# An eighth table held on chip: seven tables and 19 gathers per tile become eight and 18, on 128 partitions instead of 125

## The chip, the cores and the metric

The kernel runs on one core of one Trainium2 chip. The metric is the device time of one execution in microseconds, the median of the runs. The core's engines work through instruction queues of their own and meet at semaphores: TensorE (PE in the profile; PEld is its weight load, which overlaps the matmuls), VectorE (DVE), ScalarE (ACT), GpSimd (POOL, which here issues the indirect gathers) and SyncE (SP, which issues the plain DMAs).

## What is computed

A recommendation tower for a batch of 2048. For each sample 26 rows are looked up in 26 tables of 128 columns. One table has 125000 rows, nine have 12500, ten have 1250 and six have 1000. The 26 rows and the dense vector are multiplied pairwise, and three layers follow.

```python
e = jnp.stack([tbl_0[ids[:, 0]], ..., tbl_25[ids[:, 25]]], axis=1)          # 2048 x 26 x 128
sd = jnp.einsum('bfd,bd->bf', e, dense)
ss = jnp.einsum('bfd,bgd->bfg', e, e)
z = jnp.concatenate([dense, sd, ss[:, iu, ju]], axis=1)                     # iu < ju: 325 pairs
h = jnp.concatenate([z, dense], axis=1)
h = jnp.maximum(h @ W_top1 + b_top1, 0.0)                                   # 607 -> 512
h = jnp.maximum(h @ W_top2 + b_top2, 0.0)                                   # 512 -> 256
y = h @ W_top3                                                              # 256 -> 1
```

## The kernel before

The batch is cut into 16 tiles of 128 samples, and the tiles are taken in 8 pairs; q = 0 or 1 is the tile within a pair. The instruction order of each engine is written out by hand (STAGES, FIRST and LAST_STAGES say in which order). Pair 0 and pair 7 are written out, pairs 1 to 6 are one pass each of a loop (`pe.Fori`, L703).

**Two ways to a row.** 19 of the 26 tables are gathered: POOL issues one indirect DMA for each table and tile (L302), which puts 128 rows into a slot of `rows[q]`. There are two such buffers, one for each q. PE turns the 20 slots (dense and 19) by transposes, in five groups of four (`turn`, L573), and ACT moves each group from PSUM into `emb[q]` (L341). The other seven tables (PICKED, six of 1000 rows and one of 1250) are held in SBUF. They are loaded once as `raw` (L267, SP), 125 partitions with 8 or 10 rows each, and split into a rounded part `high` (ACT, L407) and the rest `low` (DVE, L506). `raw` has three buffers (RAWS), so SP's load of table k waits until the `low` of table k - 3 is done.

**A look-up of held tables** is made for the two tiles of a pair at once, 256 columns. PE spreads the ids over the partitions (`spread`, L545, into `psI`, four matmuls for two tables), DVE compares them with the row numbers (`mark`, L457, into `hot`, one instruction for each table, as many columns as the table has chunks times 256), and PE multiplies (`look`, L561): one matmul for each chunk of 125 rows, once with `high` and once with `low`. The seven tables form four looks: look 0, 1 and 2 have two tables of 8 chunks, look 3 has one table of 10 chunks. `hot` has two buffers and `psI` one. The semaphore `hot_ready` goes up at the last compare of a look, and `look` waits for it.

**The order on PE.** `step(pair, 0)` turns the tile's five groups, with layers 2 and 3 of an earlier tile between them, then does `products` of that tile (L603). `step(pair, 1)` does the same for the second tile, and in it the four looks of the *next* pair: look 0, turn 0, layer 2, turn 1, turn 2, layer 3, look 1, turn 3, look 2, look 3, turn 4. The spread of look 3 stands just before look 2, and DVE's `mark` of look 3 answers to it.

**What POOL and SP wait for.** SP loads ids and dense rows of a tile (L256, L257) when all five groups of the same q of the pair before are turned. POOL begins a tile's gathers when its ids are there, and each group when the same group of the tile two before is turned.

**The beginning** follows FIRST: look 0, turn 0, turn 1, look 1, turn 2, look 2, look 3, turn 3, turn 4 of pair 0. ACT takes `high` of a table at the place that SPLIT_BEFORE names, DVE takes `low` of a look's tables behind that look's marks. SP issues the weights (L269 to L274) behind the last table.

Of the kernel before, what the change touches and what calls it, by code (L numbers as in the profile page):

```python
# [26 lines left out]
F32 = mybir.dt.float32  # L27
# [3 lines left out]
ALU = mybir.AluOpType  # L31
# [5 lines left out]
VOCAB = [125000, 1000, 1250, 1250, 12500, 1250, 12500, 1000, 12500, 12500, 1000, 12500, 1250,  # L37
         12500, 12500, 12500, 1250, 1000, 1250, 1250, 1000, 1250, 1000, 1250, 1250, 1250]


NP = 7
PICKED = sorted(range(NF), key=lambda f: (VOCAB[f], f))[:NP]
KR = 125
CHS = [VOCAB[f] // KR for f in PICKED]
assert all(VOCAB[f] % KR == 0 and VOCAB[f] <= 2048 for f in PICKED)
GATHERED = [f for f in range(NF) if f not in PICKED]
NV = NF + 1

VECTORS = [NF] + GATHERED + PICKED
NR = 1 + len(GATHERED)  # L50
SLOT = 32
P = 128
TILES = BATCH // P
PAIRS_OF_TILES = TILES // 2
H1, H2 = 512, 256
M1, M2 = H1 // P, H2 // P

# [11 lines left out]

LOOK = [list(range(k, min(k + 2, NP))) for k in range(0, NP, 2)]  # L70
LOOKS = len(LOOK)
LOOK_CH = max(sum(CHS[k] for k in ks) for ks in LOOK)
HOTS = 2
# [13 lines left out]

FIRST = [("look", 0), ("turn", 0), ("turn", 1), ("look", 1), ("turn", 2), ("look", 2), ("look", 3),
         ("turn", 3), ("turn", 4)]
SPLIT_BEFORE = {("look", 0): [0, 1, 2, 3], ("turn", 0): [4], ("look", 1): [5], ("look", 2): [6]}  # L90
assert sum(SPLIT_BEFORE.values(), []) == list(range(NP))
RAWS = 3
PASSAGE = [(q, kind, g) for q in range(2) for stage in STAGES[q] for kind, g in stage]
BANK = {x: n % TBANKS for n, x in enumerate(PASSAGE)}

# [4 lines left out]
QUADS = 4  # L100
PER_QUAD = P // QUADS
PER_BANK = PER_QUAD // GRAM_BANKS
# [15 lines left out]
def build(nc, dense, ids, ids_picked, tables, w1_pairs, w1_dense, b1, w2, b2, w3, out):  # L118
    with ExitStack() as ctx:
# [6 lines left out]

        ident = sb("ident", [P, P])
        w1p = sb("w1p", [KP, KT, H1])
        w1d = sb("w1d", [D, 2, H1])
        w1x = sb("w1x", [D, H1])  # L130
        w2s = sb("w2s", [P, M1, H2])
        w3s = sb("w3s", [P, M2])
        b1s = sb("b1s", [P, M1])
# [7 lines left out]

        raw = [sb(f"raw{j}", [KR, max(CHS), D]) for j in range(RAWS)]
        high = [sb(f"high{k}", [KR, CHS[k], D], F32R) for k in range(NP)]
        low = [sb(f"low{k}", [KR, CHS[k], D], F32R) for k in range(NP)]

        row_i = {ch: sb(f"row_i{ch}", [KR, ch], I32) for ch in sorted(set(CHS))}
        row_f = {ch: sb(f"row_f{ch}", [KR, ch]) for ch in sorted(set(CHS))}
        ids_int = sb("ids_int", [P, TILES * NP], I32)
        ids_h = sb("ids_h", [P, 2 * NP], F16)
        ident_h = sb("ident_h", [P, P], F16)  # L150
        hot = [sb(f"hot{r}", [KR, LOOK_CH, 2 * P], F32R) for r in range(HOTS)]
# [10 lines left out]
        psT = [ctx.enter_context(nc.psum_tensor(f"psT{b}", [P, GROUP, P], F32)) for b in range(TBANKS)]  # L162
# [21 lines left out]
        gathered = [[sem(f"gathered{q}_{g}") for g in range(NG)] for q in range(2)]  # L184
        raw_loaded = [sem(f"raw_loaded{j}") for j in range(RAWS)]
        high_ready = sem("high_ready")
        low_ready = sem("low_ready")
        ident_h_ready = sem("ident_h_ready")
        rows_numbered = sem("rows_numbered")
# [58 lines left out]
        @block.sync  # L248
        def _(sp):
            def load(pair, q, fresh):  # L250
                if not fresh:


                    sp.wait_ge(transposed, 2 * NG * pair + (NG * q - NG))
                at = bass.ds((2 * pair + q) * P, P)
                sp.dma_start(idx[q][:, :], ids[at, :]).then_inc(ids_loaded[q], 16)  # L256
                sp.dma_start(rows[q][:, 0, :], dense[at, :]).then_inc(dense_loaded[q], 16)  # L257

            sp.dma_start(ids_int[:, :], ids_picked).then_inc(picks_loaded, 16)
            load(0, 0, True)  # L260
            for k, f in enumerate(PICKED):
                if k == 2:
                    load(0, 1, True)
                if k >= RAWS:

                    sp.wait_ge(low_ready, k + 1 - RAWS)
                sp.dma_start(raw[k % RAWS][:, 0:CHS[k], :],  # L267
                             tables[f].rearrange("(p c) d -> p c d", c=CHS[k])).then_inc(raw_loaded[k % RAWS], 16)
            sp.dma_start(w1d[:, :, :], w1_dense).then_inc(consts_loaded, 16)  # L269
            sp.dma_start(w1p[:, :, :], w1_pairs).then_inc(consts_loaded, 16)  # L270
            sp.dma_start(b1s[:, :], b1).then_inc(consts_loaded, 16)
            sp.dma_start(w2s[:, :, :], w2).then_inc(consts_loaded, 16)
            sp.dma_start(b2s[:, :], b2).then_inc(consts_loaded, 16)
            sp.dma_start(w3s[:, :], w3).then_inc(consts_loaded, 16)  # L274
            with sp.Fori(1, PAIRS_OF_TILES) as pair:
                load(pair, 0, False)
                load(pair, 1, False)

        @block.gpsimd
        def _(pool):  # L280
            nc.gpsimd.memset(ident[:, :], 0.0).then_inc(ident_zeroed, 1)
            pool.wait_ge(ident_zeroed, 1)
            nc.gpsimd.affine_select(out=ident[:, :], in_=ident[:, :], compare_op=ALU.not_equal, fill=1.0,
                                    base=0, pattern=[[-1, P]], channel_multiplier=1).then_inc(ident_ready, 1)
            for ch in row_i:
                nc.gpsimd.iota(row_i[ch][:, :], pattern=[[1, ch]], base=0,
                               channel_multiplier=ch).then_inc(rows_numbered, 1)

            freed = pool.alloc_register("freed")

            def gather(pair, q, fresh):
                pool.wait_ge(ids_loaded[q], 16 * pair + 16)
                for g, slots in enumerate(GROUPS):
                    if not fresh:


                        pool.wait_ge(transposed, freed)
                        pool.reg_add(freed, freed, 1)
                    for s in slots:
                        if s > 0:  # L300
                            f = VECTORS[s]
                            pool.indirect_dma_start(  # L302
                                out=rows[q][:, s, :], out_offset=None, in_=tables[f],
                                in_offset=bass.IndirectOffsetOnAxis(ap=idx[q][:, f:f + 1], axis=0),
                            ).then_inc(gathered[q][g], 16)

            gather(0, 0, True)
            gather(0, 1, True)
            pool.reg_mov(freed, 1)
            with pool.Fori(1, PAIRS_OF_TILES) as pair:  # L310
                gather(pair, 0, False)
                gather(pair, 1, False)

        @block.scalar
        def _(act):
# [87 lines left out]

            for kind, g in FIRST:
                for k in SPLIT_BEFORE.get((kind, g), []):
                    act.wait_ge(raw_loaded[k % RAWS], 16 * (k // RAWS + 1))
                    nc.scalar.copy(high[k][:, :, :], raw[k % RAWS][:, 0:CHS[k], :]).then_inc(high_ready, 1)  # L407
                if kind == "look":
                    move_look(0, g, True)
                else:  # L410
                    move_turn(0, 0, g, True)
# [27 lines left out]
        def _(dve):  # L439
# [52 lines left out]
                nc.vector.memset(emb[q][:, :, NV:SLOT], 0.0).then_inc(pads_zeroed, 1)  # L492
            dve.wait_ge(ident_ready, 1)
            nc.vector.tensor_copy(ident_h[:, :], ident[:, :]).then_inc(ident_h_ready, 1)
            dve.wait_ge(rows_numbered, len(row_i))
            for ch in row_i:
                nc.vector.tensor_copy(row_f[ch][:, :], row_i[ch][:, :]).then_inc(row_f_ready, 1)
            dve.wait_ge(row_f_ready, len(row_i))
# [2 lines left out]
            for g in range(LOOKS):  # L501
                mark(0, g, True)
                for k in LOOK[g]:

                    dve.wait_ge(high_ready, k + 1)
                    nc.vector.tensor_tensor(low[k][:, :, :], raw[k % RAWS][:, 0:CHS[k], :],  # L506
                                            high[k][:, :, :].bitcast(F32), ALU.subtract).then_inc(low_ready, 1)

            def step(pair, q, fresh, looks):

# [23 lines left out]
        def _(pe):  # L534
# [15 lines left out]
            def look(pair, g, fresh):  # L550


                pe.wait_ge(hot_ready, LOOKS * pair + (g + 1))
                at = 0
                for j, k in enumerate(LOOK[g]):
                    if fresh:

                        pe.wait_ge(low_ready, k + 1)
                    parts = [(part, c) for part in (high[k], low[k]) for c in range(CHS[k])]
                    for m, (part, c) in enumerate(parts):  # L560
                        last = nc.tensor.matmul(psT[BANK[1, "look", g]][:, 2 * j:2 * j + 2, :], part[:, c, :],  # L561
                                                hot[g % HOTS][:, at + c, :],
                                                start=(m == 0), stop=(m == len(parts) - 1))
                    at += CHS[k]
                last.then_inc(looked_up, 1)
# [199 lines left out]
```

## Time and profile before

| | |
|---|---|
| runs | 419.36, 420.84, 421.07 us (median 420.84) |
| profiled execution, span | 419.8 us |
| busy | PE 341.1, PEld 319.3, DVE 201.1, ACT 112.2, POOL 296.8 us |
| mean granted clock of TensorE | 0.914 of full speed |

The median of the runs lies 1.0 us above the span of the profiled execution. Busy times are sums over engines that overlap. A row of the timeline gives the start, the length and the instructions merged into it, and in brackets how long the engine sat idle before and what ended that. Matmuls are pipelined, so the pace of one kind is read from the starts of two rows, not from a row's length.

### The profile page before, as it was taken

To read this page: it belongs to the slowest core of one execution; us is meant where nothing else is said; L and a number is where in the kernel's file an instruction comes from. 1 tells how busy PE (TensorE), PEld (TensorE's weight loads), DVE (VectorE), ACT (ScalarE), POOL (GpSimd) and SP (SyncE) were. 2 spreads that over 40 slices of the span, in tenths; PEclk is the share of its full clock that TensorE was granted. 3 is DMA by queue.
4 is the path that set the end of the run, shared out by engine and by line. 5 is a ranking of instruction groups with operands and counts; after the bars stand their busy time and mean duration, and the time that the engine had idled before them with its cause. 6 is when DMAs were issued, how large, how long until landed. Compare 5 with 4: busy or idle time off the path is not lost.

```text
span 419.8 us, 14492 instructions
## 1 busy us (share of the span) xinstructions
PE 341.1 (81%) x6336; PEld 319.3 (76%) x6336; DVE 201.1 (48%) x133; ACT 112.2 (27%) x296; POOL 296.8 (71%) x312
## 2 busy tenths in 40 slices
PE   1718577998994899849999399975999589999977
PEld 0707567988993899748999399975899479998866
DVE  5673287256724377043670448512692437704320
ACT  2131211342321413214233123221323141333413
POOL 6777777477777777777777777767777777777700
PEclk9969896999998699987999689995999979999989
DMA  5467321112122221222212222122212122121100
GB/s 117 153 191 186 116 61 52 47 48 63 55 61 55 61 59 56 61 55 62 57 50 67 56 59 59 52 56 55 65 52 65 50 59 61 50 61 53 53 9 2
DMA packets 16340, 27.84 MB, mean 66 GB/s; under 512 B 8096, under 2 KB 10160, under 8 KB 16272
## 3 DMA queue, kind: packets, MB, share of 16 engines
q0 software_dynamic: 9728, 19.94, 17.4%
q1 hardware_dynamic: 6512, 6.81, 5.6%
q8 instruction: 64, 1.05, 1.1%
q14 instruction: 4, 0.03, 0.0%
q10 hardware_dynamic: 32, 0.01, 0.0%
HBM read 26.73 MB, written 0.01 MB: 64 GB/s over the span
## 4 chain that ended last, share of the span: by engine, by line
PE 70%; issue 13%; DMA 9%; POOL 3%; DVE 2%; ACT 2%; ACTq 0%; SPq 0%; POOLq 0%
PE psT L561 24%; PE psG L603 12%; PE psH L635 10%; PE psT L573 9%; DMA raw<-tbl 9%; PE psF L648 8%; POOL rows L302 3%; PE psH L626 3%; PE psF L656 2%; PE psI L545 1%; DVE low L506 1%; PE psF L616 1%; ACT high L407 1%; DVE hot L457 1%; DMA rows<-tbl,idx 1%
## 5 line engine op out<-in xcount | busy, mean ns | idle before, releaser
L302 POOL DMA_INDIRECT rows<-tbl,idx x304 | 295.9, 973 | 100.6 <-issue 88.7
L457 DVE TENSOR_TENSOR hot<-psI,row_f 125x2048 fp32r<-125x2048 f32 (+1 forms) x56 | 130.2, 2361 | 77.9 <-PE psI L545 70.4
L480 DVE STREAM_TRANSPOSE gram<-psG 128x864 f32<-128x864 f32 (+1 forms) x32 | 42.9, 1423 | 106.0 <-PE psG L603 106.0
L561 PE MATMUL psT<-hot,high 125*128 125x256 f32 x464 | 70.3, 297 | 19.0 <-ACT xT L347 9.4
L573 PE MATMUL psT<-ident,rows 128*128 128x128 f32 x320 | 53.7, 303 | 36.3 <-issue 34.5
L561 PEld LDWEIGHTS psT<-hot,high 125*128 125x128 f32 x464 | 62.3, 200 | 21.4 <-ACT xT L347 9.5
L573 PEld LDWEIGHTS psT<-ident,rows 128*128 128x128 f32 x320 | 40.8, 156 | 40.7 <-issue 39.2
L561 PE MATMUL psT<-hot,low 125*128 125x256 f32 x464 | 67.3, 290 | 0.0
L603 PE MATMUL psG<-emb 128*32 128x27 f32 x4096 | 55.5, 196 | 9.6 <-issue 5.5
L341 ACT COPY emb<-psT 128x512 f32<-128x512 f32 x80 | 46.2, 591 | 63.9 <-PE psT L573 62.0
L561 PEld LDWEIGHTS psT<-hot,low 125*128 125x128 f32 x464 | 62.4, 200 | 0.0
L603 PEld LDWEIGHTS psG<-emb 128*32 128x32 f32 x4096 | 46.2, 109 | 19.2 <-issue 14.5
L635 PE MATMUL psH<-feat,w1p 117*128 117x128 f32 x372 | 47.5, 285 | 0.0
L635 PEld LDWEIGHTS psH<-feat,w1p 117*128 117x128 f32 x372 | 44.4, 198 | 0.8 <-ACT feat L361 0.3
L330 ACT COPY emb<-psT 128x256 f32<-128x256 f32 (+1 forms) x32 | 12.3, 383 | 105.5 <-PE psT L561 105.5
L648 PE MATMUL psF<-h,w2s 128*128 128x128 f32 x256 | 39.8, 320 | 0.0
L648 PEld LDWEIGHTS psF<-h,w2s 128*128 128x128 f32 x256 | 38.4, 237 | 0.3 <-ACT h L371 0.2
L371 ACT ACTIVATE h<-psH,b1s 128x128 f32<-128x128 f32 x62 | 17.8, 369 | 64.1 <-PE psH L635 64.1
L545 PE MATMUL psI<-ident_h,ids_h 128*125 128x128 f16 x112 | 12.8, 235 | 11.2 <-DVE hot L457 8.2
L545 PEld LDWEIGHTS psI<-ident_h,ids_h 128*125 128x125 f16 x112 | 11.3, 148 | 11.7 <-DVE hot L457 8.6
L379 ACT ACTIVATE h<-psF,b2s 128x128 f32<-128x128 f32 x32 | 10.0, 363 | 30.4 <-PE psF L648 30.4
L506 DVE TENSOR_TENSOR low<-raw,high 125x1024 fp32r<-125x1024 f32 (+1 forms) x7 | 8.8, 1259 | 18.0 <-ACT high L407 18.0
(34 smaller groups left out, 123.0 us busy)
## 6 DMA issues: line engine op xcount, KB each, us to landing
rows<-tbl,idx POOLq DMA_INDIRECT x304, 2.5
raw<-tbl SPq DMA_DIRECT2D x6, 500.0 KB
rows<-dense SPq DMA_DIRECT2D x16, 64.0 KB
w1p<-w_pairs SPq DMA_DIRECT2D x1, 702.0 KB
raw<-tbl SPq DMA_DIRECT2D x1, 625.0 KB
w1d<-w_dense SPq DMA_DIRECT2D x1, 512.0 KB
w2s<-w SPq DMA_DIRECT2D x1, 512.0 KB
idx<-ids SPq DMA_DIRECT2D x16, 13.0 KB
```

The costliest lines, as they stand in the source:

```text
L302: pool.indirect_dma_start(out=rows[q][:, s, :], out_offset=None, in_=tables[f], in_offset=bass.IndirectOffsetOnAxis(ap=idx[q][:, f:f + 1], ...
L341: last = nc.scalar.copy(emb[q][:, :, slots[0]:slots[-1] + 1], bank[:, 0:len(slots), :].rearrange("d s b -> d b s"))
L371: nc.scalar.activation(h1[:, m, :], where[m], ACT.Relu, bias=b1s[:, m:m + 1]).then_inc(h1_ready, 1)
L457: last = nc.vector.tensor_tensor(hot[g % HOTS][:, at:at + ch, :], psI[0:KR, j, :].unsqueeze(1).broadcast_to([KR, ch, 2 * P]), row_f[ch][:, ...
L480: nc.vector.transpose(dst, src).then_inc(gram_turned, 1)
L506: nc.vector.tensor_tensor(low[k][:, :, :], raw[k % RAWS][:, 0:CHS[k], :], high[k][:, :, :].bitcast(F32), ALU.subtract).then_inc(low_ready, 1)
L545: last = nc.tensor.matmul(psI[0:KR, j, t * P:(t + 1) * P], ids_h[:, at:at + 1].broadcast_to([P, KR]), ident_h[:, :], start=True, stop=True)
L561: last = nc.tensor.matmul(psT[BANK[1, "look", g]][:, 2 * j:2 * j + 2, :], part[:, c, :], hot[g % HOTS][:, at + c, :], start=(m == 0), stop ...
L573: last = nc.tensor.transpose(psT[BANK[q, "turn", g]][:, j, :], rows[q][:, s, :], ident[:, :])
L603: last = nc.tensor.matmul(psG[c * SLOT:(c + 1) * SLOT, bank, g * NV:(g + 1) * NV], emb[q][:, b, :], emb[q][:, b, 0:NV], start=True, stop=True)
L635: last = nc.tensor.matmul(where[m], w1p[:, k, m * P:(m + 1) * P], feat[:, k, :], start=False, stop=(done is not None and m == ms[-1] and k ...
L648: last = nc.tensor.matmul(psH2[:, m, :], w2s[:, k, m * P:(m + 1) * P], h1[:, k, :], start=(k == 0), stop=(k == M1 - 1))
```

## The change

Eight tables are held, the six of 1000 rows and two of 1250, and 18 are gathered, so a tile has 19 slots to turn (groups of 4, 4, 4, 4, 3). Look 3 now has two tables of 10 chunks. A held table lies on 128 partitions: its whole part (7 or 9 rows on each partition) and, in one more chunk, the rest (104 or 98 rows). The number of chunks is the same as before, 8 for 1000 rows and 10 for 1250. Each table is loaded by two DMAs and split by two instructions on ACT and on DVE. `raw` has two buffers instead of three, so the load of table k waits for the `low` of table k - 2. The row numbers are made by two instructions for each kind of table.

```diff
-NP = 7
+NP = 8
-KR = 125
-CHS = [VOCAB[f] // KR for f in PICKED]
+KR = P = 128
+FULL = [VOCAB[f] // KR for f in PICKED]
+TAIL = [VOCAB[f] % KR for f in PICKED]
+CHS = [FULL[k] + 1 for k in range(NP)]
...
-SPLIT_BEFORE = {("look", 0): [0, 1, 2, 3], ("turn", 0): [4], ("look", 1): [5], ("look", 2): [6]}
+SPLIT_BEFORE = {("look", 0): [0, 1, 2, 3], ("turn", 0): [4], ("look", 1): [5], ("look", 2): [6], ("look", 3): [7]}
-RAWS = 3
+RAWS = 2
...
-                sp.dma_start(raw[k % RAWS][:, 0:CHS[k], :],
-                             tables[f].rearrange("(p c) d -> p c d", c=CHS[k])).then_inc(raw_loaded[k % RAWS], 16)
+                whole = KR * FULL[k]
+                sp.dma_start(raw[k % RAWS][:, 0:FULL[k], :],
+                             tables[f][0:whole, :].rearrange("(p c) d -> p c d", c=FULL[k])).then_inc(raw_loaded[k % RAWS], 16)
+                sp.dma_start(raw[k % RAWS][0:TAIL[k], FULL[k], :],
+                             tables[f][whole:VOCAB[f], :]).then_inc(raw_loaded[k % RAWS], 16)
...
-                    act.wait_ge(raw_loaded[k % RAWS], 16 * (k // RAWS + 1))
-                    nc.scalar.copy(high[k][:, :, :], raw[k % RAWS][:, 0:CHS[k], :]).then_inc(high_ready, 1)
+                    act.wait_ge(raw_loaded[k % RAWS], 32 * (k // RAWS + 1))
+                    nc.scalar.copy(high[k][:, 0:FULL[k], :], raw[k % RAWS][:, 0:FULL[k], :])
+                    nc.scalar.copy(high[k][0:TAIL[k], FULL[k], :],
+                                   raw[k % RAWS][0:TAIL[k], FULL[k], :]).then_inc(high_ready, 1)
...
+                        kr = KR if c < FULL[k] else TAIL[k]
-                        last = nc.tensor.matmul(psT[BANK[1, "look", g]][:, 2 * j:2 * j + 2, :], part[:, c, :],
-                                                hot[g % HOTS][:, at + c, :],
+                        last = nc.tensor.matmul(psT[BANK[1, "look", g]][:, 2 * j:2 * j + 2, :], part[0:kr, c, :],
+                                                hot[g % HOTS][0:kr, at + c, :],
                                                 start=(m == 0), stop=(m == len(parts) - 1))
```

What stands on PE in the loop, in `step(pair, 1)`, from the spread of look 3 to the last turn, before (high4 to high6 are the parts of tables 4 to 6, hot0 and hot1 the two buffers of one-hot columns, psT0 to psT2 the PSUM banks):

```order
L545 MATMUL psI<-ident_h,ids_h 125x128 x2
L583 REGISTER_ALU
L561 MATMUL psT2<-hot0,high4 128x256 x8
L561 MATMUL psT2<-hot0,low4 128x256 x8
L561 MATMUL psT2<-hot0,high5 128x256 x8
L561 MATMUL psT2<-hot0,low5 128x256 x8
L583 REGISTER_ALU
L553 REGISTER_ALU
L561 MATMUL psT0<-hot1,high6 128x256 x10
L561 MATMUL psT0<-hot1,low6 128x256 x10
L583 REGISTER_ALU
L573 MATMUL psT1<-ident,rows1 128x128 x4
```

And the same stretch after:

```order
L557 MATMUL psI<-ident_h,ids_h 128x128 x4
L596 REGISTER_ALU
L574 MATMUL psT2<-hot0,high4 128x256 x8
L574 MATMUL psT2<-hot0,low4 128x256 x8
L574 MATMUL psT2<-hot0,high5 128x256 x8
L574 MATMUL psT2<-hot0,low5 128x256 x8
L596 REGISTER_ALU
L565 REGISTER_ALU
L574 MATMUL psT0<-hot1,high6 128x256 x10
L574 MATMUL psT0<-hot1,low6 128x256 x10
L574 MATMUL psT0<-hot1,high7 128x256 x10
L574 MATMUL psT0<-hot1,low7 128x256 x10
L596 REGISTER_ALU
L586 MATMUL psT1<-ident,rows1 128x128 x3
```

Twenty matmuls (high7 and low7) and two spreads are new in this place; one transpose is gone.

On DVE the marks of looks 2 and 3 stand in the loop's second half, behind the copy of the first tile's products, before:

```order
L488 COPY packed<-gram 128x351
L450 REGISTER_ALU
L457 TENSOR_TENSOR hot<-psI,row_f 125x2048 x2
L450 REGISTER_ALU
L457 TENSOR_TENSOR hot<-psI,row_f 125x2560
L474 REGISTER_ALU
```

and after:

```order
L497 COPY packed<-gram 128x351
L459 REGISTER_ALU
L466 TENSOR_TENSOR hot<-psI,row_f 128x2048 x2
L459 REGISTER_ALU
L466 TENSOR_TENSOR hot<-psI,row_f 128x2560 x2
L483 REGISTER_ALU
```

The mark of look 3 is now two instructions of 2560 columns; nothing else in the place moved.

## Rows read from the trace of the kernel before

**Rows 1.** The page: busy times, and the chain that ended last, by engine.

```profile
PE 341.1 (81%) x6336; PEld 319.3 (76%) x6336; DVE 201.1 (48%) x133; ACT 112.2 (27%) x296; POOL 296.8 (71%) x312
PE 70%; issue 13%; DMA 9%; POOL 3%; DVE 2%; ACT 2%; ACTq 0%; SPq 0%; POOLq 0%
```

**Rows 2.** The waits, POOL's gathers: who for whom, total us, times, longest.

```profile
POOL rows L302 <- issue: 88.7, 291, 0.3
POOL rows L302 <- DMA idx<-ids: 10.1, 7, 4.0
```

**Rows 3.** Timeline of POOL: start, length, instruction, idle before and its releaser.

```profile
276.79 0.94 POOL L302 DMA_INDIRECT rows<-tbl,idx  x1 [1.70 <-DMA idx<-ids]
```

**Rows 4.** Timeline of SP's queue: loads of the second tile's ids.

```profile
81.24 0.33 SPq L256 DMA_DIRECT2D idx<-ids  x1
...
274.33 0.33 SPq L256 DMA_DIRECT2D idx<-ids  x1
...
371.12 0.33 SPq L256 DMA_DIRECT2D idx<-ids  x1
```

**Rows 5.** Timeline of PE where the loop goes back.

```profile
180.86 1.85 PE L603 MATMUL psG<-emb 128*32 128x27 f32 x128
187.30 0.68 PE L573 MATMUL psT<-ident,rows 128*128 128x128 f32 x2 [4.59 <-issue]
189.83 1.44 PE L573 MATMUL psT<-ident,rows 128*128 128x128 f32 x6 [1.85 <-issue]
```

**Rows 6.** Timeline of all engines, the stretch of looks 2 and 3.

```profile
164.82 0.28 PE L545 MATMUL psI<-ident_h,ids_h 128*125 128x128 f16 x2
...
164.90 1.18 PE L561 MATMUL psT<-hot,high 125*128 125x256 f32 x8
...
165.13 2.82 DVE L457 TENSOR_TENSOR hot<-psI,row_f 125x2560 fp32r<-125x2560 f32 x1 [2.08 <-PE psI L545]
...
168.74 1.34 PE L561 MATMUL psT<-hot,high 125*128 125x256 f32 x10
...
171.09 0.60 PE L573 MATMUL psT<-ident,rows 128*128 128x128 f32 x4
...
171.53 1.06 PE L626 MATMUL psH<-xT,w1x 128*128 128x128 f32 x8
```

**Rows 7.** The chain that ended last: loads of the first and of the last table.

```profile
2.15 7.06 DMA raw<-tbl
...
26.09 17.51 DMA raw<-tbl
```

**Rows 8.** Timeline of ACT, the beginning: the second table's high part.

```profile
13.99 1.04 ACT L407 CAST high<-raw 125x1024 fp32r<-125x1024 f32 x1 [3.72 <-DMA raw<-tbl]
```

**Rows 9.** Windows of the beginning: last three columns are PEclk, DMA share, GB/s.

```profile
20.00:22.00 2.00, 1.20 (x13) 1.04 (x11) 1.82 (x2) 0.14 (x1) 1.70 (x2) 1.00 0.47 168
...
32.00:34.00 2.00, 2.00 (x12) 2.00 (x12) 0.00 (x0) 0.00 (x0) 1.39 (x3) 0.61 1.06 218
```

**Rows 10.** Groups of instructions, forms kept apart: busy us, mean ns, idle before.

```profile
L457 DVE TENSOR_TENSOR hot<-psI,row_f 125x2048 fp32r<-125x2048 f32 x48 | 107.6, 2284 | 61.5 <-PE psI L545 54.0 <-issue 7.5
...
L506 DVE TENSOR_TENSOR low<-raw,high 125x1024 fp32r<-125x1024 f32 x6 | 7.3, 1220 | 14.4 <-ACT high L407 14.4
```

**Rows 11.** Timeline of PE, the beginning: look 2, look 3 and the turns behind it.

```profile
38.49 1.22 PE L561 MATMUL psT<-hot,high 125*128 125x256 f32 x8 [2.00 <-ACT emb L341]
...
46.56 1.92 PE L561 MATMUL psT<-hot,high 125*128 125x256 f32 x10 [4.01 <-DVE low L506]
...
51.18 1.09 PE L573 MATMUL psT<-ident,rows 128*128 128x128 f32 x8 [0.57 <-ACT side L332]
```

**Rows 12.** Timeline of PE, the last turn of the last tile.

```profile
399.81 0.63 PE L573 MATMUL psT<-ident,rows 128*128 128x128 f32 x4 [1.11 <-DMA rows<-tbl,idx]
```

**Rows 13.** Timeline of PE, layer 1 behind a short wait and without one.

```profile
176.35 4.58 PE L635 MATMUL psH<-feat,w1p 117*128 117x128 f32 x24
...
199.69 2.94 PE L635 MATMUL psH<-feat,w1p 117*128 117x128 f32 x24
```

More of the change, by code:

```diff
@@ L38 @@
          12500, 12500, 12500, 1250, 1000, 1250, 1250, 1000, 1250, 1000, 1250, 1250, 1250]
-NP = 7
+NP = 8
 PICKED = sorted(range(NF), key=lambda f: (VOCAB[f], f))[:NP]
-KR = 125
-CHS = [VOCAB[f] // KR for f in PICKED]
-assert all(VOCAB[f] % KR == 0 and VOCAB[f] <= 2048 for f in PICKED)
+KR = P = 128
+FULL = [VOCAB[f] // KR for f in PICKED]
+TAIL = [VOCAB[f] % KR for f in PICKED]
+CHS = [FULL[k] + 1 for k in range(NP)]
+assert all(TAIL) and all(VOCAB[f] <= 2048 for f in PICKED)
 GATHERED = [f for f in range(NF) if f not in PICKED]
@@ L51 @@
 SLOT = 32
-P = 128
 TILES = BATCH // P
@@ L285, in _ @@
             for ch in row_i:
-                nc.gpsimd.iota(row_i[ch][:, :], pattern=[[1, ch]], base=0,
-                               channel_multiplier=ch).then_inc(rows_numbered, 1)
+                nc.gpsimd.iota(row_i[ch][:, 0:ch - 1], pattern=[[1, ch - 1]], base=0,
+                               channel_multiplier=ch - 1).then_inc(rows_numbered, 1)
+                nc.gpsimd.iota(row_i[ch][:, ch - 1:ch], pattern=[[1, 1]], base=KR * (ch - 1),
+                               channel_multiplier=1).then_inc(rows_numbered, 1)
             freed = pool.alloc_register("freed")
@@ L494, in _ @@
             nc.vector.tensor_copy(ident_h[:, :], ident[:, :]).then_inc(ident_h_ready, 1)
-            dve.wait_ge(rows_numbered, len(row_i))
+            dve.wait_ge(rows_numbered, 2 * len(row_i))
             for ch in row_i:
@@ L505, in _ @@
                     dve.wait_ge(high_ready, k + 1)
-                    nc.vector.tensor_tensor(low[k][:, :, :], raw[k % RAWS][:, 0:CHS[k], :],
-                                            high[k][:, :, :].bitcast(F32), ALU.subtract).then_inc(low_ready, 1)
+                    nc.vector.tensor_tensor(low[k][:, 0:FULL[k], :], raw[k % RAWS][:, 0:FULL[k], :],
+                                            high[k][:, 0:FULL[k], :].bitcast(F32), ALU.subtract)
+                    nc.vector.tensor_tensor(low[k][0:TAIL[k], FULL[k], :], raw[k % RAWS][0:TAIL[k], FULL[k], :],
+                                            high[k][0:TAIL[k], FULL[k], :].bitcast(F32),
+                                            ALU.subtract).then_inc(low_ready, 1)
             def step(pair, q, fresh, looks):
```

## The prediction

> **What bounds the kernel now.** The page comes first. PE is busiest, POOL next, and the chain that ended last lies on PE for 70% [rows 1]. Busy shares alone don't decide here: a gather costs POOL 0.94 us and 0.30 us of issue behind it, and it does this 291 times without a wait [rows 2], so POOL is never far from full. The question is who waits for whom, and the timelines answer it. POOL's only long waits are for ids, 10.1 us in 7 places [rows 2]. The one at 276.79 ended 2.5 us after SP issued the ids at 274.33 [rows 3, 4], and SP issues the second tile's ids when PE has turned all five groups of that tile's predecessor. So in the later pairs POOL stands still because PE is late. PE, the other way round, has one large wait in each loop pass, 4.59 and then 1.85 us [rows 5]. Between the two stand the second and third of the four transposes of one `turn`, where the program has no semaphore at all, and the place is the one behind the loop's backward branch. No gather can be what it waits for; it is the cost of going back, and it stays. From SP's loads at 81.24 to 371.12 there are six pairs, 48.3 us each [rows 4]; POOL alone would need 38 x 1.24 = 47.1 us for its gathers. The two are close, PE is the slower, and what is added to PE in this stretch is added to the time.
>
> **PE, steady part.** Look 3 gets a table of 10 chunks, 20 matmuls. The 20 that are there take from 168.74 to 171.09 [rows 6]: +2.35 us. Two more spreads cost what two cost now, 164.82 to 164.90: +0.08. Four transposes take 0.44 (171.09 to 171.53), so two fewer in a pair give -0.22. Together +2.2 us for a pair. Seven pairs' looks stand behind the beginning (those made in pairs 0 to 6): 15.4 us. Nothing hides them, as PE waits there for nobody.
>
> **DVE's mark of look 3 becomes a wait.** Its first compare starts when the spread of look 3 is through, 165.13, and takes 2.82 [rows 6]; it ends at 167.95 under look 2, and look 3 starts at 168.74 with 0.8 us to spare. After the change two compares answer to that spread, 5.64 us, and `hot_ready` rises only at the last. With the spread 0.08 longer, the second ends at 165.21 + 5.64 = 170.85; PE is through look 2 at 168.82. PE waits 2.0 us, in each of seven pairs: 14.2 us. Behind the waiting look stand, on PE, turn 4 and the products; turn 4 is what releases SP's ids and with them POOL. The mark cannot start earlier: it needs `psI`, which the mark before holds, and the spread stands behind turn 3. The bounds are 0 (the first compare's table started alone, which the semaphore forbids) and 2.2 us, were a semaphore's way to count on both sides.
>
> **POOL.** 16 gathers fewer are 16 x 1.24 = 19.8 us of its own time. While PE bounds, all of it turns into waits for ids, except behind the last load. There the last tile's gathers run from SP's 371.12 to the last turn at 399.81, and PE waits only 1.11 us for the last of them [rows 4, 12]. One gather fewer takes this wait away, then PE's own work is next, with one transpose (0.1) fewer: -1.2 us.
>
> **The beginning.** Tables come over one after the other: the first lands at 9.21 [rows 7], the second's high part starts 4.78 later [rows 8]. The DMA engines are busy for less than half of that time (share 0.47, 168 GB/s); at 32 to 34 us, when the weights come too, the share is 1.06 at 218 GB/s [rows 9]. So the tables of 125 partitions leave engines idle that the weights, mostly of 128 partitions, use. With gathers at 64 KB in 1.24 us, 53 GB/s, that leaves 115 GB/s for tables then and 165 GB/s when all engines work. I take the second for the new layout: 500 KB in 3.1 us instead of 4.8, 625 KB in 3.9. The Trainium skill (DMA: Bandwidth & Descriptors, "Why a DMA increments its semaphore by 16 and not by 1") says that the number of engines is the largest up to 16 that divides the slowest dimension: 125 would give 5 and 128 all 16. The shares agree in direction, and no row here shows a table on 128 partitions. By the shares alone the step could also be nothing; by the page the load is quicker, as taken.
> The walk, with casts of 1.2 (1.04 and a small one), lows of 1.4 (1.22 and a small one) and marks of 4.6 for a look [rows 8, 10]: tables 0 and 1 land at 7.5 and 10.6, their lows end at 10.1 and 13.2, and only these release loads 2 and 3 (two buffers). A lone load takes 5.4 (7.5 less 2.15), so they land at 15.5 and 18.6. The marks of look 1 end at 17.8, lows 2 and 3 at 19.1 and 21.2, loads 4 and 5 land at 24.5 and 27.4. The marks of look 2 end at 25.8, lows 4 and 5 at 27.1 and 30, loads 6 and 7 (6.2 each, one behind the other) land at 33.3 and 37. The marks of look 3 wait for the spread behind look 1, about 32, and end at 38; lows 6 and 7 end at 39.5 and 41. Look 3 then needs 40 matmuls, the first 20 at full pace or, as before, 4.05 us at the slow one (46.56 to 50.6 [rows 11]); it ends between 44.3 and 47.6. Before, the last table took 17.5 us to land [rows 7] and look 3 ended at 50.6 (51.18 less the wait of 0.57). I take -4.0; the bounds are -6.3, and +2.5 if a load keeps its 4.8 us (the same walk then ends at 53).
>
> **Sum.** 419.8 - 4.0 + 15.4 + 14.2 - 1.2 = 444.2 us of span, and 1.0 for the median's distance from the span: 445.
>
> **Edits at nothing.** ACT's move of look 3 takes one slot more and that of turn 4 one fewer, in the same place. The copy of `side` has eight columns for seven and stands in DVE's idle time. The iotas and the casts of row numbers lie under the first load. If this cover were gone, each would cost a few tenths in a pair.
>
> **The rivals.**
> (a) *POOL was the bound after all.* Then 16 gathers are worth 19.8 us and the eighth table's matmuls fill waits: 420.8 - 19.8 - 1 = 400, faster. For it: POOL's cadence without a gap and its 47.1 us in a pair. Against it: its waits for ids, and that PE waits for gathers only at 399.81. It would need PE to have 4 us of slack in a pair, and its one wait has no semaphore.
> (b) *The mark hides.* If look 3 needn't wait, the sum is 431. It would need a compare of 2560 columns on 128 partitions to take 1.8 us rather than 2.82; nothing in the rows does.
> (c) *128 rows go through PE faster than 125.* Look matmuls run at 0.1175 us, transposes of 128 rows at 0.11. If 128 rows brought all 272 and 7 x 136 look matmuls to 0.11, that is some 8 us: 437. Against it: the forms differ in more than rows. The Trainium skill (TensorE: Matmul & The Clock Gate, "Why this matters for your kernels") says that a matmul over 32 rows takes the time of one over 128; by that nothing is gained here, and the sum stays at 445.
> (d) *The new wait costs the clock.* A wait of 2.00 us at 38.49 left the pace as it was, 8 matmuls in about a microsecond [rows 11]; but behind a wait of 1.55 us near 176 layer 1 took 4.58 instead of 2.94 us at half the granted clock [rows 13]. If each of the seven waits cost 1.64 us so, 456.
> (e) *Loads are no quicker:* 6.5 us more, 452.
>
> **How the numbers follow.** Forecast 445, with a chance of 0.66; (a) 0.04, (b) 0.06, (c) 0.07, (d) 0.10, (e) 0.07. The range reaches from (c) with a somewhat better beginning, 434, to (d), 456; (a) and half of (b) lie outside. A measurement of this kernel can tell about 0.5%, 2.1 us. Faster than that is (a) alone, 0.04; within it lies what is left if (b), (c) and the best beginning came together, 0.03; slower is the rest, 0.93.
>
> **What would show it.** In the profile after: a wait of about 2 us on PE at the first matmul of look 3, ended by DVE's compare, once in each pair; POOL's waits for ids in every pair, several us each, where now there are seven of 10.1 us in all; SP's loads of the second tile's ids 52.6 us apart instead of 48.3; look 3 of the beginning over by 47, with a DMA share of about 1 while tables come. The prediction is wrong if POOL has no waits for ids, if look 3 starts without a wait, or if the backward branch's wait of 6.4 us shrinks by what was added, which would mean that it was a wait for a gather.

## The result

The changed kernel takes 402.94 us (402.25 to 406.3), the kernel before 420.95 us: a ratio of 0.960 with a 95% interval of 0.954 to 0.965, 18 us faster. The forecast was 445 us, slower. The page of the changed kernel: span, busy times, the queue that brings instructions, the chain by engine.

```profile
span 400.4 us, 14833 instructions
PE 350.5 (88%) x6496; PEld 326.4 (82%) x6496; DVE 225.6 (56%) x150; ACT 115.2 (29%) x305; POOL 281.5 (70%) x298
q8 instruction: 19, 0.31, 0.3%
PE 68%; issue 12%; DVE 12%; DMA 3%; POOL 2%; ACT 1%; SPq 1%; POOLq 0%; DVEq 0%
```

PE is busier than before [rows 1], in a span that is 19.4 us shorter. The line that the prediction did not look at is the third. In the page of the kernel before it reads:

```profile
q8 instruction: 64, 1.05, 1.1%
```

64 packets of 16.4 KB against 19. PE's timeline shows where they went. In the changed kernel, at the loop's backward branch (length, instructions, idle before):

```profile
127.08 1.85 PE L616 MATMUL psG<-emb 128*32 128x27 f32 x128
129.37 1.09 PE L586 MATMUL psT<-ident,rows 128*128 128x128 f32 x8 [0.45 <-issue]
```

Where 4.59 and 1.85 us were idle [rows 5], 0.45 us is. The trace also holds the start of every packet of this queue. Before, two packets start at or beside the beginning of each of the five large stretches of idle PE, at 182.72 and 183.55 us in the one of [rows 5]. After, none starts between 128.02 and 362.05 us, which is from just ahead of the first backward branch to past the end of the loop. SP's loads of the second tile's ids, which mark the passage of the pairs, one row of before first, then three of after:

```profile
122.16 0.33 SPq L256 DMA_DIRECT2D idx<-ids  x1
```

```profile
75.50 0.33 SPq L258 DMA_DIRECT2D idx<-ids  x1
121.31 0.33 SPq L258 DMA_DIRECT2D idx<-ids  x1
...
351.90 0.33 SPq L258 DMA_DIRECT2D idx<-ids  x1
```

Before, the first of the six pairs took 40.9 us (81.24 [rows 4] to 122.16) and the other five 49.8 each (to 371.12 [rows 4]); only these five begin behind the backward branch. After, the first took 45.8 and the other five 46.1. The pair without a backward branch became longer by 4.9 us, about the 4.2 that the prediction added; the others became shorter by 3.7. The waits, as in [rows 2], with the new one in front of look 3:

```profile
POOL rows L309 <- DMA idx<-ids: 8.8, 5, 4.1
PE psT L574 <- DVE hot L466: 12.7, 7, 1.9
```

And the beginning: ACT's first two casts after, the window in which their tables come (PEclk, DMA share, GB/s at the end) before and after, and PE's look 3 and the turns behind it after.

```profile
5.71 0.94 ACT L414 CAST high<-raw 128x896 fp32r<-128x896 f32 x1 [3.68 <-DMA raw<-tbl]
8.40 0.94 ACT L414 CAST high<-raw 128x896 fp32r<-128x896 f32 x1 [1.55 <-DMA raw<-tbl]
```

```profile
4.00:6.00 2.00, 0.00 (x0) 0.00 (x0) 2.00 (x2) 0.00 (x0) 1.39 (x3) 1.00 0.60 154
```

```profile
4.00:6.00 2.00, 0.00 (x0) 0.00 (x0) 2.00 (x2) 0.29 (x1) 1.50 (x2) 1.00 0.99 343
```

```profile
35.36 2.35 PE L574 MATMUL psT<-hot,high 128*128 128x256 f32 x10 [2.59 <-DVE low L517]
...
39.33 1.35 PE L574 MATMUL psT<-hot,high 128*128 128x256 f32 x10
...
42.60 0.98 PE L586 MATMUL psT<-ident,rows 128*128 128x128 f32 x7 [0.74 <-ACT side L339]
```

The first two tables land 2.7 us apart instead of 4.8, at a DMA share of 0.99 instead of 0.60 in the same window (the 0.47 of [rows 9] is a later one), and look 3 ends at 41.9 us instead of 50.6 [rows 8, 11].

### The profile page after: what moved, and what is told of

Same layout as the page of the kernel before. It is cut to its first block, busy times and chain, and to the rows that moved or that the text cites. A ratio compares the mean times of both kernels' runs of the same rounds, so it can differ in the third digit from the quotient of the medians.

```text
span 400.4 us, 14833 instructions
## 1 busy us (share of the span) xinstructions
PE 350.5 (88%) x6496; PEld 326.4 (82%) x6496; DVE 225.6 (56%) x150; ACT 115.2 (29%) x305; POOL 281.5 (70%) x298
## 4 chain that ended last, share of the span: by engine, by line
PE 68%; issue 12%; DVE 12%; DMA 3%; POOL 2%; ACT 1%; SPq 1%; POOLq 0%; DVEq 0%
PE psT L574 26%; PE psG L616 13%; PE psH L648 10%; DVE hot L466 9%; PE psT L586 6%; PE psF L661 5%; PE psH L639 3%; POOL rows L309 2%; DMA raw<-tbl 2%; PE psF L669 2%; PE psI L557 2%; DVE gram L489 2%; PE psF L629 1%; DVE low L515 1%; DMA rows<-tbl,idx 1%
## 5 line engine op out<-in xcount | busy, mean ns | idle before, releaser
L309 POOL DMA_INDIRECT rows<-tbl,idx x288 | 280.4, 974 | 95.2 <-issue 84.9
L466 DVE TENSOR_TENSOR hot<-psI,row_f 128x2048 fp32r<-128x2048 f32 (+1 forms) x64 | 152.1, 2420 | 35.6 <-PE psI L557 35.5
L574 PE MATMUL psT<-hot,high 128*128 128x256 f32 (+2 forms) x544 | 83.9, 301 | 21.3 <-DVE hot L466 12.7
L574 PEld LDWEIGHTS psT<-hot,high 128*128 128x128 f32 (+2 forms) x544 | 74.5, 204 | 25.3 <-DVE hot L466 12.0
L574 PE MATMUL psT<-hot,low 128*128 128x256 f32 (+2 forms) x544 | 80.1, 294 | 0.0
L574 PEld LDWEIGHTS psT<-hot,low 128*128 128x128 f32 (+2 forms) x544 | 74.6, 203 | 0.0
L616 PEld LDWEIGHTS psG<-emb 128*32 128x32 f32 x4096 | 46.3, 109 | 19.8 <-issue 14.5
L337 ACT COPY emb<-psT 128x256 f32<-128x256 f32 x32 | 15.6, 488 | 150.5 <-PE psT L574 150.5
L348 ACT COPY emb<-psT 128x512 f32<-128x512 f32 (+1 forms) x80 | 44.7, 573 | 26.8 <-PE psT L586 26.8
L586 PE MATMUL psT<-ident,rows 128*128 128x128 f32 x304 | 44.3, 276 | 2.9 <-issue 1.3
L557 PE MATMUL psI<-ident_h,ids_h 128*128 128x128 f16 x128 | 13.2, 228 | 13.3 <-DVE hot L466 7.0
L639 PE MATMUL psH<-xT,w1x 128*128 128x128 f32 x124 | 16.6, 276 | 0.0
```

What stands on the lines that cost most here:

```text
L309: pool.indirect_dma_start(out=rows[q][:, s, :], out_offset=None, in_=tables[f], in_offset=bass.IndirectOffsetOnAxis(ap=idx[q][:, f:f + 1], ...
L348: last = nc.scalar.copy(emb[q][:, :, slots[0]:slots[-1] + 1], bank[:, 0:len(slots), :].rearrange("d s b -> d b s"))
L466: last = nc.vector.tensor_tensor(hot[g % HOTS][:, at:at + ch, :], psI[0:KR, j, :].unsqueeze(1).broadcast_to([KR, ch, 2 * P]), row_f[ch][:, ...
L557: last = nc.tensor.matmul(psI[0:KR, j, t * P:(t + 1) * P], ids_h[:, at:at + 1].broadcast_to([P, KR]), ident_h[:, :], start=True, stop=True)
L586: last = nc.tensor.transpose(psT[BANK[q, "turn", g]][:, j, :], rows[q][:, s, :], ident[:, :])
L616: last = nc.tensor.matmul(psG[c * SLOT:(c + 1) * SLOT, bank, g * NV:(g + 1) * NV], emb[q][:, b, :], emb[q][:, b, 0:NV], start=True, stop=True)
```

## The experiments

The theories. A: the wait at the branch is the loading of code, and whether it happens depends on where the loop's instructions lie. B: it was a wait for gathers after all, and two gathers fewer in a pair took it away. Then there is the question which part of the change is worth what. Counted in the built program, weight loads included, PE's loop is 1640 instructions from number 1723 on before, and 1680 from 1807 on after; the changed beginning alone (more look matmuls and spreads ahead of the loop) moved it.

### The kernel before, its loop moved

```diff
             spread(0, 0, True)
+            for _ in range(2 * 100):
+                pe.wait_ge(ident_h_ready, 1)
```

Two such waits become one instruction.

> The kernel before, with 100 more instructions on PE ahead of the loop (waits that are already satisfied, at a place where PE is idle), so that the loop's code begins at PE instruction 1823 instead of 1723 and nothing else changes. Theory A (the wait of 4.6 and 1.9 us at the loop's backward branch is the loading of code, and it comes or goes with where the loop's 1640 instructions lie): the packets of the instruction queue fall from 64 to about 20, the five waits fall under 0.6 us each, PE would need 41 us for a pair, and POOL with 38 gathers in 47.5 us becomes the bound: 412 to 416 us. Theory B (the wait was for gathers, and the change took it away by gathering less): nothing changes, 420 to 422 us.

Measured: 419.5 us, ratio 0.997 (0.994 to 1.001). Its page and one row of PE's timeline:

```profile
q8 instruction: 19, 0.31, 0.3%
```

```profile
227.81 1.09 PE L573 MATMUL psT<-ident,rows 128*128 128x128 f32 x4 [4.29 <-DMA rows<-tbl,idx]
```

The packets fell to 19 and the wait at the branch is gone, with POOL's gathers untouched: B falls. The time hardly moved, since now PE waits for gathers, 34.4 us in 12 places. The bound of POOL had stood right behind that of PE. The expected 412 to 416 us was missed: ten executions took 416.3 to 422.0.

### The changed kernel, its loop moved

The same lines with `2 * 136` in the changed kernel.

> The changed kernel with 136 more satisfied waits on PE ahead of the loop, so that its 1680 instructions begin at 1943 instead of 1807. Theory A: the waits of 6.4 us at the backward branch come back in five passes, the instruction queue carries 60 packets or more, and with the slower clock behind each wait (some 8.9 us a pass in the kernel before) the time is 436 to 448 us. Theory B: as the changed kernel, 402 to 405 us.

Measured: 436.1 us, ratio to the kernel before 1.037 (1.032 to 1.043).

```profile
q8 instruction: 65, 1.06, 1.1%
```

```profile
17.85 0.59 PE L557 MATMUL psI<-ident_h,ids_h 128*128 128x128 f16 x4 [14.13 <-issue]
...
141.18 1.96 PE L586 MATMUL psT<-ident,rows 128*128 128x128 f32 x8 [5.07 <-issue]
```

The wait is back, 4.1 to 5.1 us in each of five passes. It met the expected 436 to 448 us. But the first row shows that the added waits themselves held PE at the beginning (this spread starts at 17.85 us, in the changed kernel at 8.31), so this run alone doesn't price the place of the code. The next one does.

```diff
+            for _ in range(2 * 32):
+                pe.wait_ge(ident_zeroed, 1)
             pe.wait_ge(ident_h_ready, 1)
             spread(0, 0, True)
+            for _ in range(2 * 54):
+                pe.wait_ge(ident_h_ready, 1)
             for kind, g in FIRST:
                 if kind == "look" and g < LOOKS - 1:
                     spread(0, g + 1, True)
+                if kind == "look" and g == 1:
+                    for _ in range(2 * 50):
+                        pe.wait_ge(ident_h_ready, 1)
```

> The changed kernel with 136 satisfied waits ahead of the loop as in the run that shifted it, but spread over three places where PE is idle in the beginning, so that look 1 of pair 0 starts where it did. Theory A: 61 packets or more, a wait of 4 to 5 us at the backward branch in five passes, passes of 51 us instead of 46; five passes at 5 us more: 425 to 430 us. Rival (the shifted run was slow because the waits themselves delayed the beginning): 403 to 406 us.

Measured: 431.3 us, ratio 1.025 (1.019 to 1.032).

```profile
137.53 1.96 PE L586 MATMUL psT<-ident,rows 128*128 128x128 f32 x8 [5.04 <-issue]
```

```profile
80.00 0.33 SPq L258 DMA_DIRECT2D idx<-ids  x1
124.83 0.33 SPq L258 DMA_DIRECT2D idx<-ids  x1
...
380.04 0.33 SPq L258 DMA_DIRECT2D idx<-ids  x1
```

Five passes of 51.0 us instead of 46.1 make 24.6 of the 28 us; the rest is a beginning that is still 4.5 us late (80.00 for 75.50), and with it the time lies just above the expected 425 to 430. With its loop in this place the change would have made the kernel slower: 402.9 and 24.6 give an estimate of 427.5 us without the late beginning, against 420.9.

### Where the border lies

The kernel before with `2 * 30`, one look:

> The kernel before with 30 satisfied waits ahead of the loop instead of 100: the loop begins at PE instruction 1753. Theory A (code is loaded again when the loop's 1640 instructions touch eight stretches of 256 rather than seven; 1723 and 1753 both lie late in a stretch, 1823 early in the next): about 64 instruction packets and five waits of 6 us at the backward branch, as before; 420 to 423 us. Rival (any waits ahead of the loop, or another length of the program, take the loop's wait away): about 20 packets and no such wait.

Measured: 420.2 us, and 19 packets:

```profile
q8 instruction: 19, 0.31, 0.3%
```

The time of this single execution came as expected, for another reason: there is no wait at the branch, and PE waits for gathers as in the first run. The packets were expected at 64. The rival that any waits ahead of the loop take its wait away falls by the two runs above, in which such waits brought it. The border lies between 1723 and 1753, not at 1792 (7 times the 256 of the expectation), as if some 39 to 69 instructions stood ahead of those counted. That offset was fitted to these runs. One more run, with 20, 30 and 20 in the three places of the hidden version, tests that.

> The changed kernel with 70 satisfied waits ahead of the loop, in places where PE is idle. So far loop starts at 1723 and 1943 loaded their code again in each pass, 1753, 1807 and 1823 did not. If the program's count is 39 to 69 instructions short of where the code really stands, a stretch of 256 fits all of them: seven stretches touched or eight. The loop then begins at 1877 in the same stretch as the changed kernel's at 1807, about in its middle, and ends just past the next border. Theory A (the number of stretches that the loop touches, eight here): 60 packets or more and waits of 4 to 5 us at the backward branch, 425 to 432 us. Rival (only the first instruction's place decides, and a start in the last third of a stretch is the bad one): about 20 packets, no wait, 403 to 406 us.

Measured: 424.4 us, ratio to the kernel before 1.009 (1.003 to 1.016), neither of the two. Eight executions spread from 418.2 to 428.5 us; the rows are of the quickest.

```profile
q8 instruction: 37, 0.61, 0.6%
```

```profile
182.08 1.96 PE L586 MATMUL psT<-ident,rows 128*128 128x128 f32 x8 [5.01 <-issue]
...
231.14 1.09 PE L586 MATMUL psT<-ident,rows 128*128 128x128 f32 x8 [0.44 <-issue]
...
281.34 1.97 PE L586 MATMUL psT<-ident,rows 128*128 128x128 f32 x8 [4.61 <-issue]
```

Two of five passes load their code, the second and the fourth. The packets are 19, and nine more for each such pass: 19 + 2 x 9 = 37 here, 19 + 5 x 9 = 64 in the kernel before. The pairs in which the code is not loaded at the branch are not free either: the one from 221.92 to 269.60 us (SP's ids) took 47.7 us instead of 46.1, with a wait without a semaphore of 1.1 us in layer 1 beside a packet that starts at 224.14. A start in the middle of a stretch can be bad, so the rival falls. That the loop's end, just past a border, decides is what this fits, though only in two passes of five; why every second one, and whether the number differs between executions, stays open.

The Trainium skill (Runtime: NRT & Kernel Launch, "Instruction fetch mechanics") says that an engine's code comes in blocks of 256 instructions (16 KiB) and that PE holds 2048 of them, which is eight blocks. The packets' 16.4 KB agree. It also says that a taken branch to a place outside the current window of two pages stops the engine until that place is fetched. That does not fit PE here: the loop of 1680 instructions, more than six such blocks, went back five times without a packet.

By the runs here, and with the fitted offset, a loop that touches seven stretches of 256 stays, and one that touches eight goes, in every pass or in every second. What they show without that offset is that 30 instructions ahead of the loop took the wait away in the kernel before, and 136 brought it about in the changed one.

### What the layout is worth, and what the eighth table

Eight tables on 125 partitions (the kernel before with `NP = 8`, `RAWS = 2` and an entry for table 7 in SPLIT_BEFORE):

> Eight held tables and 18 gathers as in the changed kernel, with two raw buffers, but on 125 partitions with one load, one high and one low per table, as before. PE's program has the same length and place. Theory A (PE is the bound from the beginning on, so what the loads on 128 partitions save is saved in the time): tables land 4.8 us apart or later, look 3 of the beginning ends at 51 to 54 us instead of 41.9, and the time is 410 to 415 us. Rival (POOL's chain of gathers sets the end, and the beginning hides behind it): 402 to 405 us.

Measured: 419.9 us, ratio 0.992 (0.987 to 0.997). The window from 4 to 6 us, and POOL's waits:

```profile
4.00:6.00 2.00, 0.00 (x0) 0.00 (x0) 2.00 (x2) 0.00 (x0) 1.65 (x2) 1.00 0.53 143
```

```profile
POOL rows L302 <- DMA idx<-ids: 26.4, 5, 11.7
```

```profile
59.09 1.76 PE L573 MATMUL psT<-ident,rows 128*128 128x128 f32 x7 [0.74 <-ACT side L332]
```

Half the DMA share and 143 GB/s in place of 343: the layout, since all else is as in the changed kernel. Look 3 of the beginning ends at 58.4 us instead of 41.9 (51 to 54 were expected), SP's ids come late with it, POOL waits 26.4 us, and the end is 17 us later. It was expected to cost 7 to 12; with PE at 46.1 us in a pair and POOL at 45.0 neither can make up for it. This holds with two `raw` buffers; eight tables on 125 partitions with three were not run.

Seven tables on 128 partitions (the changed kernel with `NP = 7`), its loop where it was, and the same with the loop moved by 100 (20, 45 and 35 waits in the three places):

> Seven tables and 19 gathers as before, but on 128 partitions with two loads for each table, as in the change. PE's program ahead of the loop and in it is as long as before, so the waits at the backward branch stay (64 packets). If the layout alone is worth what the run with eight tables on 125 partitions suggests (17 us): 403 to 406 us. Theory A (the quicker beginning helps PE, but POOL's 304 gathers at 1.25 us and the tail behind them hold the end at some 414 us): 411 to 416 us.

> Seven tables on 128 partitions, with 100 satisfied waits ahead of the loop, in places where PE is idle: the loop begins at 1823. The quick beginning and no wait at the backward branch, both without the eighth table. Theory A (POOL with 38 gathers in a pair is then the bound): PE waits for gathers in each pair, POOL waits for ids at most once, 411 to 416 us; the rest to the changed kernel's 403 is then the eighth table's 16 gathers. Rival (the eighth table is worth nothing by itself): 402 to 405 us.

Measured: 414.7 us (0.984; 0.980 to 0.989) and 413.8 us (0.983; 0.978 to 0.988). PE's timeline in the first and the second:

```profile
172.64 0.69 PE L586 MATMUL psT<-ident,rows 128*128 128x128 f32 x2 [4.64 <-issue]
175.37 1.44 PE L586 MATMUL psT<-ident,rows 128*128 128x128 f32 x6 [2.05 <-issue]
```

```profile
176.90 1.08 PE L586 MATMUL psT<-ident,rows 128*128 128x128 f32 x4 [4.58 <-DMA rows<-tbl,idx]
```

Both met the expected 411 to 416 us. A wait for code has turned into a wait for gathers of the same length. With 19 gathers a tile POOL's chain holds the end, whatever PE gains. In the second run a pair took 48.0 us; four pairs lie between these two loads of ids:

```profile
158.26 0.33 SPq L258 DMA_DIRECT2D idx<-ids  x1
...
350.29 0.33 SPq L258 DMA_DIRECT2D idx<-ids  x1
```

All runs side by side, medians in us:

| tables, partitions | code loaded in each pass | code stays |
|---|---|---|
| 7, 125 | 420.9 (before) | 419.5 |
| 7, 128 | 414.7 | 413.8 |
| 8, 125 | not run | 419.9 |
| 8, 128 | 431.3 | 402.9 (the change) |

The eighth table is worth 11 us where loads are quick and code stays (413.8 to 402.9), and costs 17 where code is loaded in each pass (414.7 to 431.3, of which some 4 are the late beginning that the added waits made).

### The new wait in front of look 3

```diff
                     at += ch
+                    if g == LOOKS - 1 and j == 0:
+                        last.then_inc(hot_first, 1)
                 last.then_inc(hot_ready, 1)
...
-                pe.wait_ge(hot_ready, LOOKS * pair + (g + 1))
+                if g == LOOKS - 1:
+                    pe.wait_ge(hot_first, pair + 1)
+                else:
+                    pe.wait_ge(hot_ready, LOOKS * pair + (g + 1))
                 at = 0
                 for j, k in enumerate(LOOK[g]):
+                    if g == LOOKS - 1 and j == 1:
+                        pe.wait_ge(hot_ready, LOOKS * pair + (g + 1))
```

> The changed kernel, but look 3 starts when the first of its two tables is compared, and waits for the second between the two (one more semaphore). Theory A: the wait of 1.8 us in front of look 3, once in each of seven pairs, goes; PE needs 44.2 us for a pair, POOL 45.0, POOL's waits for ids (1.5 and 1.3 us in the middle) go too, and the time falls by 4 to 7 us, to 396 to 399 us. Rival (DVE's second compare ends too late for the second table too, or POOL sets the pace already): 402 to 404 us.

Measured: 399.3 us (397.3 to 400.5), ratio 0.949 (0.942 to 0.955), the fastest of all, just above the expected 396 to 399, with 19 packets. PE's waits for DVE in front of look 3 are gone, POOL's for ids fell from 8.8 to 3.8 us, and late in the run PE waits for gathers:

```profile
353.53 0.52 PE L594 MATMUL psT<-ident,rows 128*128 128x128 f32 x3 [2.01 <-DMA rows<-tbl,idx]
```

So 12.7 us of waits gave back 3.6: POOL's 45.0 us for a pair (36 gathers of 1.25 us) is the next bound.

## Why the prediction was wrong

**The step that failed** is the sentence on the wait behind the backward branch: "it is the cost of going back, and it stays". That no semaphore stands there was right, and the runs confirm that it is code. That it stays was assumed, with no row behind it. The prediction's own sign against it, that this wait shrinks, came, but its reading, a gather, did not hold. The change made PE's code ahead of the loop and in it longer, and so moved the loop to a place where nothing is loaded again. Of the 43.8 us between the forecast span of 444.2 and the measured 400.4, 39 lie in the six pairs (52.6 forecast, 46.1 measured). The run with the code moved back gives 51.0 for a pair. Even there the sum is too high, since a pass of 49.8 with 4.2 more would be 54.0: this wait cost 8.9 us in a pass before (49.8 less 40.9) and 4.9 in the moved kernel (51.0 less 46.1), where it comes in one piece and not in two. So it was not a fixed cost either. The error lies in the baseline: the 48.3 us for a pair that the sum took as PE's work held five passes of 49.8 with the wait, and the slower pace behind it (a mean granted clock of 0.56 from 187.30 to 195.00 us), and one of 40.9 without.

**What bounds the kernel.** PE did, with this wait in it; without it POOL's gathers do (47.1 us in a pair by the prediction, 48.0 in the run with seven tables on 128 partitions and the loop moved). The prediction gave rival (a) 0.04 because it would need 4 us of slack on PE; the wait for code was that slack. Its time of 400 us was near in part by luck, by a mechanism that was half right: POOL's 19.8 us turned out to be 11, since PE, at 46.1, became the bound again.

**Terms that held.** Look 3's wait: 2.0 us forecast, 1.8 to 1.9 measured in seven places. The matmuls: 40 in 4.8 us at the full clock, against 2 x 2.35. That is 0.12 us for one, so rival (c), quicker matmuls on 128 rows, falls. (Its 8 us are right for eight pairs of 136 look matmuls; the 272 beside the 7 x 136 counts one set too many.)

**Terms of another size.** The beginning: look 3 ends at 41.9 us, forecast 46.6 with an end of the range at 44.3. The rate for tables on all engines was taken as 165 GB/s from a window in which weights and 125-partition tables were mixed; from 4 to 6 us the new layout moved 343 GB/s. Two loads in a row landed 2.7 us apart, forecast 3.1, and a lone load took 3.5 us from SP's issue to the cast (9.48 to 12.94), forecast 5.4. So look 3 started at 35.36, about 6 us earlier than in the walk's slow case (47.6 less 6.4 for its 40 matmuls), and then did run at the slow pace that the prediction allowed for: its first 20 matmuls took 3.97 us. By queue, from the trace's packets, SP's loads filled 0.28 of the 16 engines from 12 to 22 us before, and 0.99 from 4 to 6 us after. The Trainium skill's rule (DMA: Bandwidth & Descriptors, "Why a DMA increments its semaphore by 16 and not by 1") gives 5 engines for 125 partitions and 16 for 128. The shares agree, as 5 of 16 is 0.31. This term was not only mis-sized but under-rated: with eight tables it decides 17 us, as the beginning is never made up for. The tail is a smaller case: 48.5 us from the last ids to the end, 47.5 forecast, so the 1.2 us that it was to gain came to 0.2.

**Rival (d)**, the clock behind the new wait, came true in three pairs of seven. Timeline of the changed kernel, two pairs, the first of the 40 matmuls and what follows them:

```profile
115.80 1.45 PE L574 MATMUL psT<-hot,high 128*128 128x256 f32 x10 [1.81 <-DVE hot L466]
...
120.64 0.49 PE L586 MATMUL psT<-ident,rows 128*128 128x128 f32 x3
...
161.27 2.08 PE L574 MATMUL psT<-hot,high 128*128 128x256 f32 x10 [1.80 <-DVE hot L466]
...
167.63 0.49 PE L586 MATMUL psT<-ident,rows 128*128 128x128 f32 x3
```

The granted clock of these two stretches (the column behind the engines; then DMA share and GB/s):

```profile
115.80:120.64 4.84, 4.84 (x41) 4.84 (x42) 0.00 (x0) 0.00 (x0) 3.62 (x5) 1.00 0.18 47
161.27:167.63 6.36, 6.36 (x40) 6.36 (x41) 0.00 (x0) 0.00 (x0) 4.84 (x6) 0.73 0.21 55
```

The same 40 matmuls take 4.8 us at the full clock and 6.4 at a mean of 0.73, partly at the lower level, behind waits of the same length. It was priced at 1.64 us, and cost 1.5 in each of three pairs; what tells these pairs from the others stays open. (The stretch from which the price was taken, 176.35 to 180.86 us before, had a mean of 0.62, so it was not at half the clock throughout.)

## What to carry to other kernels

An engine that stands still where no semaphore is may be waiting for its own code: look at the packets of the instruction queue, and count the loop's instructions before a change makes them more. Such a wait is neither fixed nor a price of the change; it can come and go with a few dozen instructions ahead of the loop, so two kernels are compared only when both have it or neither has. Where two engines lie within a few per cent of each other, taking a wait from one gives almost nothing until the other is relieved too, here by the gathers, and a layout that spreads the loads over more DMA engines can decide more than either: here 17 us with eight tables, 6 with seven (419.5 to 413.8).

## What was not expected of the hardware

A loop of 1640 instructions on PE loaded its code again in each pass when it began at instruction 1723, and never when it began at 1753 or 1823; one of 1680 did so from 1943 on, never from 1807, and in two passes of five from 1877. A pass that loads costs nine packets of 16.4 KB, 4.1 to 5.1 us of standing still, in the two kernels with seven tables 1.8 to 2.5 us more between two transposes. A wait on a semaphore that is long satisfied is not free on PE: with 100 instructions of two such waits each between its first two spreads PE stood still there for 10.2 us, and with 136 for 14.1, some 0.10 us for one.
